# A transformer block on one core: batch 0 of the attention reordered on four engines, and five smaller moves

## The chip, the cores and the metric

The kernel runs on one core of a Trainium2 chip. The core has a matrix engine (TensorE, PE in the profile), three elementwise engines (VectorE = DVE, ScalarE = ACT, GpSimd = POOL), a queue that only issues DMAs (SyncE = SP), and 16 DMA engines. Each engine works through its own list of instructions in order, and the engines meet only at semaphores. The metric is the device time in microseconds of one execution. Time before: 365.74 us, median of 3 runs (365.56 to 366.65).

## The reference: what is computed

```python
# x: (8, 128, 512); 32 query heads, 8 key/value heads of 16, I = 1376
h = einsum('bsi,boi->bso', x as (4, 256, 512), weight[adapter_ids])   # here: one adapter matrix per batch of 128
q, k, v = h @ wq.T, h @ wk.T, h @ wv.T ; q, k = rope(q), rope(k)
scores = q k^T / 4, causal; softmax; out = attn v ; x = x + out @ wo.T
y = x @ W.T + b + 2 * (x @ A[slot]) @ B[slot]                          # LoRA of rank 16
ffn: g, u = qlinear(y); x + qlinear(silu(g) * u)                      # 4-bit weights plus a rank 32 part
```

With 128 tokens to a batch, the chunk selection of the reference keeps every causal key, so it falls away. Results are kept to fp32 accuracy: most operands are split in a high and a low part (`hi`, `lo`), and one product of two such is three matmuls (`split3`: hi*hi, hi*lo, lo*hi).

## The kernel before, in words

The 8 batches are worked in two halves (`i` = 0, 1) of four batches (`b` = 0 to 3) of 128 tokens. In a half a "pair" `h` is two batches. The stages of a half, as the PE runs them:

- `condition(b)` (L1072): 16 blocks of adapter weights times inputs. In half 0 adapter 0 comes in four DMAs (semaphores `s_w0[k]`) and the others in one each (`s_wc[b]`), all issued by SP.
- `project(h, t)` (L1096): keys (t = 0), the four query groups (t = 1 to 4) and values (t = 5) of pair `h`. Two of them share a PSUM bank (`PROJ_BANK`) and raise `s_proj`. Then DVE does `rotate(h, n)` (L810: times sine, times cosine, shuffle), POOL `rope_sum(h, j)` (L684), ACT `q_hi` and `q_pair` (together `q_both`, L503), POOL `q_lo` (L691), and SP packs the parts into `q4` and `k4` (`pack_hi`, `pack_lo`).
- Row maxima. Scores are first computed for the maxima alone (`scores`, L1119), in the order of the list `ORDER`: for each batch "late 0", "late 1" and "early", two pieces each, then "max" and, for b < 2, "vt". DVE reads each piece (`maxima`, L840), PE transposes the result (`turn_max`), and `store_shift` (DVE for batch 1, ACT for the others) writes it to `shift`, from where DMAs put it as extra rows into `q4`. In the code `read_next` and `issue_next` go down that list. "vt" transposes the values.
- Attention, in `batch(b, after)` (L1254). `scores_turned(s)` makes the scores of one key/value head again, turned and with the shift built in (a `pair` is two of them). ACT takes the exponential (`exps`, L582), POOL masks it (`affine_select`, L746), and PE multiplies with ones (`sums`, L1193) and values (`values`, L1178), four heads at a time in the four column groups of the array. ACT copies the values out (`evacuate`), DVE makes reciprocals of the sums, `normalise` multiplies, and `attention_hi` and `attention_lo` split the result into `att`. The last batch does this per query group (L953 to L959 on DVE, L606 on ACT, L757 on POOL).
- `project_out(h, o)` (L1281): output block `o` (of four) of pair `h`, 12 matmuls.
- The second linear layer (`second`, L1309), in four steps k of 12 matmuls, with the LoRA product `x @ A` in 16 matmuls (L1321) ahead of step 2, each batch into its own 32 columns of the array. DVE turns these into `lorah` (L977, L980), which the last step uses (L1333, L1334).
- The feed-forward layers, 11 + 6 weight chunks (L1348 to L1392), then the next half.

All orders are written out by hand. In batch 0 the exponentials of ACT are interleaved with the remaining work of pair 1 (its `q_both`, its masked keys `k_masked`, and `v_rows`), and so are the selects of POOL with `rope_sum` and `q_lo` of pair 1, and the PE's batch 0 with `project(1, 5)`. `keep_warm` (L1060) runs two matmuls whose result nobody reads.

## Time and profile before

| what | value |
|---|---|
| runs | 365.74 us median of 3 (365.56 to 366.65) |
| profiled execution | 365.47 us, of which 363.4 us are the span from the first to the last instruction |
| PE busy | 346.1 us (95%) |
| DVE, ACT, POOL busy | 231.3, 169.6, 151.3 us (64%, 47%, 42%) |
| DMA | 46.82 MB, mean 129 GB/s |
| mean granted PE clock | 0.995 |
| chain that ended last | PE 72%, POOL 6%, DVE 6%, DMA 5%, ACT 5%, SP's queue 3% |

The busy shares say that PE has some 17 us in which nothing runs on it. The chain of waits says more: it is followed back from the last instruction and shows at each place which engine the end depended on. It leaves PE at the start (DMA), and in the two attention stages, about 44 to 96 us and 220 to 255 us. In the rows below, a line such as `50.15 0.41 DVE L860 ... [0.56 <-PE bank L1158]` is: start, duration, engine, line, operation, output and input; in brackets the idle time ahead of it and what ended it.

### The profile page before, as it was taken

The page shows a single profiled execution, that of the slowest core. Times are in us where ns is not written, and L with a number is a line of the kernel's source. Part 1 is how long each engine was busy: PE and PEld are TensorE (multiplying, and loading weights), DVE is VectorE, ACT ScalarE, POOL GpSimd, SP SyncE. Part 2 cuts the span into 40 slices and gives each one's busy share as a digit, 9 for nine tenths or more (in the row PEclk, how much of TensorE's full clock was granted, in tenths as well). Part 3 has the DMA queues.
Part 4 walks back from the last instruction along what each step waited for, and adds up shares of the span by engine and source line. Part 5 has one row for each costly group of instructions (what it writes and reads, how often), then busy time and mean ns, then how long its engine had stood idle before and what let it go on. Part 6 is the DMA issues. An engine that isn't in the chain of part 4 may idle for free.

```text
span 363.4 us, 5609 instructions
## 1 busy us (share of the span) xinstructions
PE 346.1 (95%) x2049; PEld 260.8 (72%) x2049; DVE 231.3 (64%) x358; ACT 169.6 (47%) x321; POOL 151.3 (42%) x167
## 2 busy tenths in 40 slices
PE   7899989899999999999999998889999999999995
PEld 3888833238788888888899985332798888888884
DVE  0166858767775599993431677695643658999524
ACT  0458266666522576663000617666520346777300
POOL 7127876864920033332033617777391003333400
PEclk9999989999999999999999999999999999999999
DMA  7954232470323334335085333333203333334003
GB/s 277 396 240 166 83 119 84 193 243 2 138 93 117 116 124 149 133 123 197 0 251 213 101 119 118 103 118 92 87 0 117 115 115 116 117 118 132 11 1 115
DMA packets 22636, 46.82 MB, mean 129 GB/s; under 512 B 2514, under 2 KB 13906, under 8 KB 21202
## 3 DMA queue, kind: packets, MB, share of 16 engines
q1 hardware_dynamic: 22034, 44.97, 35.7%
q10 hardware_dynamic: 576, 1.51, 1.2%
q8 instruction: 16, 0.26, 0.3%
q14 instruction: 10, 0.08, 0.1%
HBM read 36.37 MB, written 2.10 MB: 106 GB/s over the span
## 4 chain that ended last, share of the span: by engine, by line
PE 72%; POOL 6%; DVE 6%; DMA 5%; ACT 5%; SPq 3%; issue 2%; ACTq 0%; DVEq 0%; POOLq 0%
PE bank L1357 11%; PE bank L1358 11%; PE bank L1056 7%; PE bank L1057 6%; PE bank L1058 6%; PE bank L1388 5%; PE bank L1387 5%; PE bank L1199 3%; PE bank L1078 3%; DMA slots<-in_proj_w_dram 3%; DVE nrm L871 3%; POOL ring L746 3%; PE bank L1362 3%; ACT ring L582 2%; DMA stage<-in_cond_w_dram 2%
## 5 line engine op out<-in xcount | busy, mean ns | idle before, releaser
L1358 PE MATMUL bank<-arena,wf 128*128 128x512 f32 x176 | 69.0, 392 | 0.0
L1357 PE MATMUL bank<-arena,wf 128*128 128x512 f32 x176 | 68.9, 391 | 0.0
L746 POOL TENSOR_SCALAR_AFFINE_SELECT ring<-ring 128x512 f32<-128x512 f32 x64 | 41.0, 666 | 18.8 <-ACT ring L582 18.5
L582 ACT ACTIVATE ring<-bank 128x512 f32<-128x512 f32 x64 | 34.4, 594 | 16.0 <-PE bank L1175 14.3
L625 ACT ACTIVATE wf<-stage 128x512 fp32r<-128x512 int32 x32 | 19.9, 630 | 46.1 <-PE bank L1362 41.5
L769 POOL TENSOR_TENSOR xc<-slots,xc 128x512 fp32r<-128x512 f32 x8 | 11.0, 1373 | 72.2 <-ACT xc L642 72.2
L1357 PEld LDWEIGHTS bank<-arena,wf 128*128 128x128 f32 x176 | 33.0, 188 | 7.4
L1358 PEld LDWEIGHTS bank<-arena,wf 128*128 128x128 f32 x176 | 33.0, 188 | 7.3
L851 DVE TENSOR_REDUCE mx<-bank 128x4 f32<-128x512 f32 (+1 forms) x48 | 30.7, 682 | 10.3 <-PE bank L1149 7.8
L1013 DVE SCALAR_TENSOR_TENSOR slots<-slots 128x512 f32<-128x512 f32 x22 | 34.6, 1574 | 0.8
L871 DVE RECIPROCAL nrm<-bank 128x128 f32<-128x128 f32 x32 | 28.5, 926 | 9.8 <-PE bank L1199 9.8
L769 POOL TENSOR_TENSOR arena<-slots,arena 128x512 fp32r<-128x512 f32 x14 | 19.0, 1357 | 32.8 <-ACT arena L642 32.8
L1056 PE MATMUL bank<-xc,projw 128*128 128x256 f32 x96 | 28.7, 299 | 0.8 <-DVE projw L799 0.7
L1058 PE MATMUL bank<-xc,projw 128*128 128x256 f32 x96 | 27.0, 281 | 0.0
L1057 PE MATMUL bank<-xc,projw 128*128 128x256 f32 x96 | 26.9, 281 | 0.0
L1002 DVE TENSOR_SCALAR wf<-stage 128x512 fp32r<-128x512 int32 x34 | 14.1, 420 | 18.2 <-PE bank L1388 10.9
L1175 PEld LDWEIGHTS bank<-arena,k 64*128 64x128 f32 x64 | 6.9, 186 | 23.6 <-ACT ring L582 15.6
L807 DVE TENSOR_TENSOR xc<-bank,xc 128x512 fp32r<-128x512 f32 x8 | 5.5, 692 | 26.2 <-ACT xc L479 26.2
L1388 PE MATMUL bank<-arena,wf 128*128 128x512 f32 x56 | 21.8, 390 | 0.0
L1387 PE MATMUL bank<-arena,wf 128*128 128x512 f32 x56 | 21.8, 389 | 0.0
L1056 PEld LDWEIGHTS bank<-xc,projw 128*128 128x128 f32 x96 | 18.1, 188 | 3.7 <-issue 3.1
L1025 DVE SCALAR_TENSOR_TENSOR slots<-bank,slots 128x512 f32<-128x512 f32 x22 | 15.2, 692 | 8.2 <-ACT slots L650 8.2
(146 smaller groups left out, 824.9 us busy)
## 6 DMA issues: line engine op xcount, KB each, us to landing
stage<-in_gu_q_dram SPq DMA_DIRECT2D x22, 512.0 KB, 3.5
stage<-in_dn_q_dram SPq DMA_DIRECT2D x10, 512.0 KB, 3.3
stage<-in_cond_w_dram SPq DMA_DIRECT2D x4, 1024.0 KB, 9.3
arena<-arena SPq DMA_DIRECT2D x32, 128.0 KB, 2.1
raw<-in_cond_w_dram SPq DMA_DIRECT2D x3, 1024.0 KB, 6.7
arena<-slots SPq DMA_DIRECT2D x16, 128.0 KB, 2.1
stage<-in_c_w_dram SPq DMA_DIRECT2D x2, 1024.0 KB, 5.1
out_dram<-slots SPq DMA_DIRECT2D x8, 256.0 KB, 5.1
```

The lines of the kernel that those rows point to most:

```text
L582: nc.scalar.activation(exps(i, s), bank[ST_BANK[(8 * b + n) % 3]][:, :], ACT.Exp, scale=QK_SCALE).then_inc(s_exp, 1)
L746: nc.gpsimd.affine_select(out=p, in_=p, compare_op=ALU.is_ge, fill=0.0, base=0, pattern=[[0, GROUPS], [1, S]], channel_multiplier=-1).then ...
L851: nc.vector.tensor_reduce(to, ps, AX_X, ALU.max).then_inc(s_max, 1)
L871: nc.vector.reciprocal(nrm[:, b % 2, S * j:S * j + S], bank[1][:, S * j:S * j + S]).then_inc(s_rec, 1)
L1013: nc.vector.scalar_tensor_tensor(out=u, in0=th, scalar=0.5, in1=u, op0=ALU.mult, op1=ALU.mult).then_inc(s_h, 1)
L1056: mm(ps, whi, xhi, start=start, stop=False)
L1057: mm(ps, whi, xlo, start=False, stop=False)
L1058: return mm(ps, wlo, xhi, start=False, stop=stop)
L1357: mm(ps[w][:, :], wt[:, w, k, :], xb[:, 0, k, :], start=(k == 0), stop=False)
L1358: mm(ps[w][:, :], wt[:, w, k, :], xb[:, 1, k, :], start=False, stop=(k == KB - 1))
L1387: mm(bank[4 + o][:, :], wt, hid(n, 0), start=(n == 0), stop=False)
L1388: last = mm(bank[4 + o][:, :], wt, hid(n, 1), start=False, stop=(n == I_TILES - 1))
```

## The change: what it does

1. Two adapter loads of half 0 (batches 1 and 2) become two DMAs of half the size each (`load_halves`), and `condition(1)` and `condition(2)` go through the inputs in the manner of batch 0, two output blocks at a time, so that the first half is enough to begin.
2. Batch 0 is reordered. PE: the "late 1" scores of batch 1 stand ahead of `project(1, 5)`, not behind. DVE: `rotate(1, 1)` stands behind the five next readings, the last of which is `store_shift(1)`. ACT: `q_both(1, 1)` stands behind the fourth exponential and not the second, `q_both(1, 2)` behind the sixth and not the fourth; `k_masked` moves ahead. POOL: `rope_sum(1, 1)` and `(1, 2)` stand ahead of the fifth select and not the third, `q_lo(1, 1)` and `rope_sum(1, 3)` ahead of the seventh, `q_lo(1, 2)` goes to batch 1. Two banks of `PROJ_BANK` change places, which moves PE's waits for `rotate` (`s_cos`).
3. In both halves the shift row of batch 3 is sent by two DMAs of SP instead of one of SP and one of ACT.
4. `project_out(0, 0)` runs inside batch 3, ahead of `values(3, 0)`, where `keep_warm(2)` was; `project_out(0, 1)` takes its old place ahead of `sums`.
5. The LoRA matmuls run with the batch as the inner loop, and DVE waits for all four batches before it begins.
6. On DVE one reciprocal fewer stands ahead of `attention_lo(1)`.

What stands on DVE in batch 0 of half 0 before, from the reading of the first "late" pieces of batch 1 (`TENSOR_REDUCE`) on; `nrm` is the sine product, the shuffle closes a `rotate`, `shift` is `store_shift(1)`:

```order
L851 TENSOR_REDUCE mx<-bank 128x4 [waits s_S] x2
L819 TENSOR_TENSOR nrm<-bank,table 128x512 [waits s_sw,s_proj]
L822 TENSOR_TENSOR slots<-bank,table 128x2x256
L831 STREAM_SHUFFLE slots<-nrm 128x512 [waits s_rope,s_sin]
L851 TENSOR_REDUCE mx<-bank 128x4 [waits s_S] x2
L851 TENSOR_REDUCE mx<-bank 128x2x4 [waits s_S] x2
L860 TENSOR_SCALAR shift<-bank 16x2x2x64 [waits s_mT]
L819 TENSOR_TENSOR nrm<-bank,table 128x256 [waits s_sw,s_proj]
L822 TENSOR_TENSOR slots<-bank,table 128x256
L831 STREAM_SHUFFLE slots<-nrm 128x256 [waits s_krope,s_rope,s_sin]
```

and after the change:

```order
L859 TENSOR_REDUCE mx<-bank 128x4 [waits s_S] x4
L859 TENSOR_REDUCE mx<-bank 128x2x4 [waits s_S] x2
L868 TENSOR_SCALAR shift<-bank 16x2x2x64 [waits s_mT]
L827 TENSOR_TENSOR nrm<-bank,table 128x512 [waits s_sw,s_proj]
L830 TENSOR_TENSOR slots<-bank,table 128x2x256
L839 STREAM_SHUFFLE slots<-nrm 128x512 [waits s_rope,s_sin]
L827 TENSOR_TENSOR nrm<-bank,table 128x256 [waits s_sw,s_proj]
L830 TENSOR_TENSOR slots<-bank,table 128x256
L839 STREAM_SHUFFLE slots<-nrm 128x256 [waits s_krope,s_rope,s_sin]
```

The whole of `rotate(1, 1)` (the three rows with 128x512 and 128x2x256) has moved from behind the second reading to behind the shift, which waits for PE's transpose of the maxima.

What stands on ACT there before; `ring` is an exponential, `arena` twice is one `q_both`, `wf` is `k_masked`, `slots` is `v_rows`:

```order
L582 ACTIVATE ring<-bank 128x512 [waits s_ST] x2
L494 ACTIVATE arena<-slots 128x256 [waits s_rope]
L499 ACTIVATE arena<-arena 128x4x64 [waits s_qhi]
L582 ACTIVATE ring<-bank 128x512 [waits s_ST] x2
L489 ACTIVATE wf<-khi,table 128x256 [waits s_khi] x2
L494 ACTIVATE arena<-slots 128x256 [waits s_rope]
L499 ACTIVATE arena<-arena 128x4x64 [waits s_qhi]
L582 ACTIVATE ring<-bank 128x512 [waits s_ST] x2
L509 ACTIVATE slots<-bank 128x256 [waits s_cos]
L489 ACTIVATE wf<-khi,table 128x256 [waits s_khi] x2
L494 ACTIVATE arena<-slots 128x256 [waits s_rope]
L499 ACTIVATE arena<-arena 128x4x64 [waits s_qhi]
```

and after:

```order
L591 ACTIVATE ring<-bank 128x512 [waits s_ST] x2
L497 ACTIVATE wf<-khi,table 128x256 [waits s_khi] x2
L591 ACTIVATE ring<-bank 128x512 [waits s_ST] x2
L497 ACTIVATE wf<-khi,table 128x256 [waits s_khi] x2
L502 ACTIVATE arena<-slots 128x256 [waits s_rope]
L507 ACTIVATE arena<-arena 128x4x64 [waits s_qhi]
L591 ACTIVATE ring<-bank 128x512 [waits s_ST] x2
L517 ACTIVATE slots<-bank 128x256 [waits s_cos]
L502 ACTIVATE arena<-slots 128x256 [waits s_rope]
L507 ACTIVATE arena<-arena 128x4x64 [waits s_qhi]
L502 ACTIVATE arena<-slots 128x256 [waits s_rope]
L507 ACTIVATE arena<-arena 128x4x64 [waits s_qhi]
```

Four exponentials instead of two now stand ahead of the first `q_both` (the second one here waits `s_rope`), and two of the three stand behind the sixth exponential.

```diff
@@ -31,7 +31,7 @@
 U_CHUNKS = W_CHUNKS - I_TILES % 2
-PROJ_BANK = ((4, 5, 6), (0, 7, 1))
+PROJ_BANK = ((4, 5, 6), (7, 0, 1))
@@ -228,6 +228,7 @@
         s_w0 = [sem(f"s_w0{n}") for n in range(KB)]
+        s_w12 = [sem(f"s_w12{n}") for n in range(4)]
@@ -306,6 +307,13 @@
+            def load_halves(b):
+                a = sp.value_load(ids_sb[0:1, b:b + 1], min_val=0, max_val=ADAPTERS - 1)
+                for c in range(2):
+                    at = slice(2 * H * c, 2 * H * c + 2 * H)
+                    sp.dma_start(adapter[b][:, at], cond_w[bass.ds(a, 1), :, at].rearrange("a p n -> p (a n)")
+                                 ).then_inc(s_w12[2 * b + c - 2], 16)
@@ -319,8 +327,8 @@
                                      ).then_inc(s_w0[k], 16)
-                    load_adapter(0, 1)
-                    load_adapter(0, 2)
+                    load_halves(1)
+                    load_halves(2)
@@ -360,7 +368,7 @@
                     sp.wait_ge(s_shift, i * NB + b + 1)
-                    for r in range(2 if b == 1 else 1):
+                    for r in range(2 if b % 2 else 1):
@@ -456,7 +464,7 @@
                           xT[0].rearrange("p k n -> p (k n)")).then_inc(s_x[0], 16)
-            act.wait_ge(s_wc[1], 16)
+            act.wait_ge(s_w12[1], 16)
@@ -518,9 +526,10 @@
                                          ACT.Copy, scale=-1.0).then_inc(s_shift, 1)
-                    act.wait_ge(s_shift, i * NB + b + 1)
-                    act.dma_start(f(q4[67:68, :, :, S * b:S * b + S]),
-                                  f(shift[8:16, b % 2, :])).then_inc(s_srow[b % 2], 16)
+                    if b % 2 == 0:
+                        act.wait_ge(s_shift, i * NB + b + 1)
+                        act.dma_start(f(q4[67:68, :, :, S * b:S * b + S]),
+                                      f(shift[8:16, b % 2, :])).then_inc(s_srow[b % 2], 16)
@@ -582,15 +591,15 @@
                         if b == 0 and n == 1:
-                            q_both(1, 1)
-                        elif b == 0 and n == 3:
...
                             k_masked(1, 1)
-                            q_both(1, 2)
+                        elif b == 0 and n == 3:
+                            k_masked(1, 2)
+                            k_masked(1, 3)
+                            q_both(1, 1)
...
                             v_rows(1)
-                            k_masked(1, 2)
-                            k_masked(1, 3)
+                            q_both(1, 2)
@@ -722,15 +731,14 @@
                     for n in range(NKV):
-                        if b == 0 and n == 2:
+                        if b == 0 and n == 4:
...
                             rope_sum(1, 2)
-                        elif b == 0 and n == 4:
+                        elif b == 0 and n == 6:
                             q_lo(1, 1)
-                        elif b == 0 and n == 6:
-                            q_lo(1, 2)
...
                         elif b == 1 and n == 0:
+                            q_lo(1, 2)
@@ -910,7 +918,6 @@
                     read(n)
-                rotate(1, 1)
@@ -934,6 +941,7 @@
                 read_next(5)
+                rotate(1, 1)
@@ -944,9 +952,9 @@
                 normalise(1)
-                reciprocals(2, (0, 1))
+                reciprocals(2, (0,))
                 attention_lo(1)
-                reciprocals(2, (2, 3))
+                reciprocals(2, (1, 2, 3))
@@ -971,7 +979,7 @@
                 for b in range(NB):
-                    dve.wait_ge(s_lh, i * NB + b + 1)
+                    dve.wait_ge(s_lh, i * NB + NB)
@@ -1078,15 +1086,20 @@
-                    if i == 0 and b == 0:
+                    if i == 0 and b < 3:
...
                             for k in range(KB):
-                                pe.wait_ge(s_w0[k], 16)
+                                if b == 0:
+                                    pe.wait_ge(s_w0[k], 16)
+                                else:
+                                    pe.wait_ge(s_w12[2 * b - 2 + k // 2], 16)
                                 for o in (first, first + 2):
-                                    block(o, k)
+                                    last = block(o, k)
+                                    if b == 1 and first and k == KB - 1:
+                                        last.then_inc(s_cond, 1)
                         return
-                    pe.wait_ge(s_wc[b], i * 16 + 16 if b else 16)
+                    pe.wait_ge(s_wc[b], i * 16 + 16 if b == 3 else 16)
@@ -1251,24 +1264,42 @@
+                def project_out(h, o):
+                    at = pair_tokens(h)
+                    if h == 0 and o == 0:
+                        if i == 0:
+                            pe.wait_ge(s_wolo, KB)
+                        pe.wait_ge(s_alo, i * LOW3 + 1)
+                        pe.wait_ge(s_alo2, i * LOW + 1)
+                    for j in range(GROUPS):
+                        if h:
+                            pe.wait_ge(s_alo, i * LOW3 + j + 2)
+                        last = split3(bank[4 + o][:, at], wow[:, 0, j, P * o:P * o + P], wow[:, 1, j, P * o:P * o + P],
+                                      att[:, 0, j, at], att[:, 1, j, at], j == 0, j == GROUPS - 1)
+                    if h:
+                        last.then_inc(s_wo, 1)
...
                     pair(b, 0)
-                    if b == 0:
-                        project(1, 5)
...
                     else:
-                        pe.wait_ge(s_cos, (2 * i + 1) * UNITS + 2)
+                        project(1, 5)
+                        pe.wait_ge(s_cos, (2 * i + 1) * UNITS + 1)
...
                     issue_next(after[2])
-                    if b > 1:
+                    if b == 0:
+                        pe.wait_ge(s_cos, (2 * i + 1) * UNITS + 2)
+                    elif b == 2:
                         keep_warm(2, S_BANK[0])
+                    elif b == 3:
+                        project_out(0, 0)
@@ -1278,30 +1309,16 @@
-                def project_out(h, o):
-                    at = pair_tokens(h)
-                    for j in range(GROUPS):
-                        if h:
-                            pe.wait_ge(s_alo, i * LOW3 + j + 2)
-                        last = split3(bank[4 + o][:, at], wow[:, 0, j, P * o:P * o + P], wow[:, 1, j, P * o:P * o + P],
-                                      att[:, 0, j, at], att[:, 1, j, at], j == 0, j == GROUPS - 1)
-                    if h:
-                        last.then_inc(s_wo, 1)
...
                 batch(3, (0, 0, 0, 0))
-                if i == 0:
-                    pe.wait_ge(s_wolo, KB)
-                pe.wait_ge(s_alo, i * LOW3 + 1)
-                pe.wait_ge(s_alo2, i * LOW + 1)
-                project_out(0, 0)
+                project_out(0, 1)
...
                 values(NB - 1, 1)
-                for o in range(1, KB):
-                    project_out(0, o)
+                project_out(0, 2)
+                project_out(0, 3)
@@ -1316,12 +1333,13 @@
                         pe.wait_ge(s_la, (i + 1) * 16 * NB)
-                        for b in range(NB):
-                            for kk in range(KB):
+                        for kk in range(KB):
+                            for b in range(NB):
...
                                           tile_position=(0, 32 * b))
-                            last.then_inc(s_lh, 1)
+                                if kk == KB - 1:
+                                    last.then_inc(s_lh, 1)
```

## Rows read from the trace of the kernel before

**Rows 1.** The chain of waits, half 0, batch 0 (start us, us, what).

```profile
44.74 0.59 ACT ring L582
...
45.40 0.48 POOL ring L746
...
46.63 0.71 POOL slots L689
...
47.36 0.42 ACT arena L494
...
48.23 0.97 ACT ring L582 x2
...
53.22 0.70 POOL slots L689
...
54.81 0.49 ACT ring L582
...
56.65 0.62 PE bank L1199
```

**Rows 2.** Timeline of DVE, 42 to 54 us (start us, us, engine, line, instruction).

```profile
43.90 0.68 DVE L819 TENSOR_TENSOR nrm<-bank,table 128x512 f32<-128x512 f32 x1
...
45.10 0.75 DVE L831 STREAM_SHUFFLE slots<-nrm 128x512 f32<-128x512 f32 x1
46.90 2.69 DVE L851 TENSOR_REDUCE mx<-bank 128x4 f32<-128x512 f32 x4 [1.05 <-PE bank L1149]
50.15 0.41 DVE L860 TENSOR_SCALAR shift<-bank 16x256 fp32r<-16x256 f32 x1 [0.56 <-PE bank L1158]
```

**Rows 3.** Timeline of PE, 46 to 52 us.

```profile
46.70 0.40 PE L1175 MATMUL bank<-arena,k 64*128 64x512 f32 x2
...
49.73 0.38 PE L1158 MATMUL bank<-table,mx 128*16 128x128 f32 x2 [0.47 <-DVE mx L851]
50.16 1.93 PE L1188 MATMUL bank<-ring,vpad 128*32 128x512 f32 x8
```

**Rows 4.** Windows: busy us (x) of PE, PEld, DVE, ACT, POOL; PEclk; DMA share; GB/s.

```profile
50.00:51.00 1.00, 0.95 (x7) 0.23 (x8) 0.85 (x3) 0.97 (x3) 0.71 (x2) 0.50 0.07 22
```

**Rows 5.** Timeline of ACT, half 1, batch 2.

```profile
243.68 0.68 ACTq L522 DMA_DIRECT2D arena<-shift  x1
244.46 0.60 ACT L563 ACTIVATE pv<-bank 128x512 f32<-128x512 f32 x1 [0.82 <-ACT shift L518]
```

**Rows 6.** Timeline of PE, half 1, batches 2 and 3.

```profile
245.16 1.06 PE L1188 MATMUL bank<-ring,vpad 128*32 128x512 f32 x8 [0.60 <-ACT pv L563]
...
251.49 0.61 PE L1063 MATMUL bank<-warm 128*128 128x512 bf16 x2
252.72 1.07 PE L1188 MATMUL bank<-ring,vpad 128*32 128x512 f32 x8 [0.62 <-POOL ring L746]
...
254.15 0.38 PE L1056 MATMUL bank<-xc,wow 128*128 128x256 f32 x1
...
255.76 0.64 PE L1199 MATMUL bank<-ring,ones 128*32 128x512 f32 x4
```

**Rows 7.** Timeline of POOL, half 1, last batch.

```profile
263.10 0.46 POOL L757 TENSOR_TENSOR xc<-nrm,xc 128x128 fp32r<-128x128 f32 x1 [0.73 <-ACT xc L606]
```

**Rows 8.** The chain of waits, half 0, second linear layer.

```profile
94.64 1.71 POOL arena L763
...
96.48 0.47 PE bank L1056
```

**Rows 9.** Timeline of PE, half 0, LoRA.

```profile
99.40 2.46 PE L1321 MATMUL bank<-xres,loraA 128*32 128x128 f32 x32
...
105.32 0.39 PE L1333 MATMUL bank<-lorah,loraBp 128*128 128x512 f32 x1
```

**Rows 10.** Timeline of DVE, half 0, LoRA.

```profile
104.61 0.36 DVE L980 SCALAR_TENSOR_TENSOR lorah<-lorah,table,bank 32x128 fp32r<-32x128 f32 x1
```

**Rows 11.** The chain of waits, start of half 0.

```profile
9.31 10.84 DMA slots<-in_proj_w_dram
```

## Prediction

> **What bounds the kernel now.** First the page's engine table: PE is busy for 95% of the span, so the end can only move by PE's own work or by the 17 us in which it has none. Then the chain of waits, to see where those lie. It leaves PE at the start of half 0 and through the attention of both halves, and batch 0 is the piece with the least PE in it: an exponential on ACT, a select on POOL, `rope_sum` on POOL, `q_hi` on ACT, exponentials again, a second `rope_sum`, the seventh exponential, and so to `sums(0, 1)` at 56.65 [rows 1]. Between the first exponential and these sums lie 11.9 us, and the rows name no piece of PE. ACT is held there because an exponential stands behind a `q_both`, which waits for a `rope_sum`. Then the timelines of DVE, PE, ACT and POOL, for the durations. Half 1 runs the same orders, so what is worked out for one half counts twice unless I say otherwise. Durations come from the profiled execution, 365.47 us: a span of 363.4 and 2.1 around it, 0.3 under the median of 365.74. I add to 365.47.
>
> **Batch 0 reordered (part 2 of the change).** This is the large term. I walk through half 0 from the first exponential at 44.74; nothing ahead of it changes its order.
>
> - PE: the late scores and `project(1, 5)` only change places, so the second pair of turned scores still comes at 46.70 [rows 3]. ACT has only `k_masked` ahead of it now, so exponentials 3 and 4 start about 0.5 behind the pair, at 47.2, where `q_both(1, 1)` held them until 48.23 [rows 1]. That is 1 us won, for two exponentials.
> - DVE: the late pieces, read at 46.90 behind `rotate(1, 1)` before [rows 2], are now read at about 45.3, just behind their scores, so the early scores on PE no longer wait for them. These follow the pair at 46.9 and take some 0.8 until DVE can begin (an estimate from the order of the matmuls; ends 0.6 and 1.2). Their two readings, 0.67 each (2.69 for four), run from 47.7 to 49.0. PE's transpose comes 0.14 behind a last reading (46.90 + 2.69 = 49.59, to 49.73), and DVE's shift 0.42 later, at 49.6; it takes 0.4 [rows 2, 3]. So `rotate(1, 1)` starts at 49.95; before, it started at 43.90 and took 1.95 (to 45.10 + 0.75). It ends at 51.9.
> - POOL and ACT: `rope_sum(1, 1)` follows at once, `q_hi` 0.73 later and the next exponential 0.87 after that (46.63, 47.36, 48.23 [rows 1]): the fifth is at 53.55. The selects start 0.66 behind it and two take 1.23 (44.74, 45.40, 46.63), `q_lo` takes 0.7 like `rope_sum`: the second `rope_sum` is at 56.15. The seventh exponential stood 1.59 behind it (53.22 to 54.81): 57.7. The sums stood 1.84 behind that: 59.55.
>
> So `sums(0, 1)` moves from 56.65 to 59.55: +2.9 us. ACT waited some 1.6 us for `q_hi(1, 1)` (two exponentials, 0.97, from 44.74, then nothing until 47.36), and now from about 49 until 52.7. DVE fitted that rotation into a gap before; now it idles in the gap. Behind the sums all engines follow in the old spacing: DVE's reciprocals wait for them, and the sums of batch 1 wait for the reciprocals. Queued behind the waits: on POOL select 5, on PE `values(0, 0)`, which now waits for the rotation's bank (51), but still comes ahead of the exponential that the next turned scores need. Two `q_lo` instead of one stand ahead of the ninth select, priced at 0, at most 0.7. SP packs the last of them 0.6 later in respect of everything else, for scores of batch 2: 0, at most 0.6. Cost: 2.9 per half. Ends: 1.4 (if the rotation starts 1.5 sooner than I have it) and 3.5.
>
> **Last shift by one queue (part 3).** ACT spends 0.68 on issuing the DMA at 243.68, and copies the values out only at 244.46; PE waited 0.60 for that copy alone [rows 5, 6]. Without the issue the copy can follow `store_shift`, and PE's wait goes, but no more, as PE is then busy with what stands ahead. What is late next are the exponentials of that batch, and they follow the copy. SP issues one DMA more, so one shift row lands about 0.7 later, for the scores of batch 3: cost 0, at most 0.7. Gain 0.6 per half, ends 0 and 0.7.
>
> **Output block inside batch 3 (parts 4 and 6).** Before, PE ran warm matmuls at 251.49, waited 0.62 for a select, and ran `values(3, 0)` at 252.72. A block of `project_out` takes 1.61 (254.15 to 255.76) [rows 6]. In the place of the warm matmuls it ends at 253.10, so these values, and the sums of batch 3, come 0.38 later. In exchange PE has 1.6 less to do behind the sums. But there it meets another wait: the sums start DVE's last reciprocals, and the last piece of `att` leaves POOL at 263.56 [rows 7]. Before, PE had sums, sums and values (about 1 each) and three blocks to do from 255.76, and came to the first block that needs this piece at about 263, just in time. With one block fewer it waits over 1 us. Of the work saved I count 0.15 in half 1. In half 0 even that is lost: POOL's string of low parts, which starts with the same piece of `att`, sets PE's restart at 96.48 [rows 8]. Net +0.38 in half 0 and +0.23 in half 1; ends -1.2 (were the reciprocals not in the way) and +0.4.
>
> **LoRA passes alternating (part 5).** Before, 32 matmul instructions of 128 columns took 2.46 us [rows 9]. `values` is the same kind of work with the column groups alternating: 8 of 512 columns, as many columns in all, in 1.07 [rows 6]. I take 1.2 us as gain, near that row; ends 0 and 1.4. In half 1 PE is the bound there and all of it counts. In half 0 `lorah` is the limit: its last operation ends at 104.97 and PE used it at 105.32 [rows 9, 10]. DVE is busy with other low parts until it begins, so waiting for all four batches costs nothing; it begins some 0.3 earlier at best, through the first block of pair 1. So 0.65 counts.
> The Trainium skill, "TensorE: Matmul & The Clock Gate", section "The mechanism", says that a weight load overlaps running matmuls only if their row groups differ. All LoRA tiles share the row groups, so by it each round would pay its load too, an estimate of 2.1 us for the passes; the gain would be 0.3 in each half and the time 1.2 us higher. The 1.07 of the `values` row speaks against it.
>
> **Adapter halves (part 1).** The path at the start is not the adapters but the last piece of the projection weights, whose DMA ends at 20.15 [rows 11]; ACT and DVE split it, and PE goes on. What PE gains in `condition(1)` it waits off there. Two more issues on SP push later loads back a little, for or against that piece. I take -0.2; ends -1.0 and +0.5.
>
> **Sum.** Half 0: 2.9 - 0.6 + 0.38 - 0.65 - 0.2 = +1.83. Half 1: 2.9 - 0.6 + 0.23 - 1.2 = +1.33. Together +3.16: 368.6 us.
>
> **Rivals.**
> - *The clock falls (slower still).* At 50 us the granted clock was 0.50, that is 1.2 GHz, after a stretch in which PE had waited for DVE, and `values(0, 0)` took 1.93 instead of 1.07 [rows 3, 4, 6]. Before, this lay beside the path of ACT and POOL and cost nothing. After, PE has some 6 us of gaps between 48 and 59.5, and if the lower level lasts into the sums and the scores behind them, PE's pieces on the path there (about 1 us of sums, 1.5 of scores and sums of batch 1, by the 1.07 of the row) nearly double: +1 per half, 370.6 in all. For it: the row. Against it: the mean granted clock of 0.995 says that it ended soon by itself.
>   The Trainium skill, same page, "HAM oscillation — how this bites in real kernels", describes short bursts with waits between them, at which the clock falls again each time; this is that case.
> - *The exponentials do not need the rotation so soon (faster).* If the two early exponentials and the earlier readings make up for the held ones, so that `sums(0, 1)` is not late, the other parts remain: 0.6 twice, -0.61 for the blocks, 0.65, 1.2 and 0.2, that is 2.6 us: 362.8. It turns where the reordering costs 1.3 per half. For it: all four engines wait in that batch, so an early release on one may move the others. Against it: select 5 and exponential 5 stand behind the rotation in their queues, and the shift ahead of it cannot be had before 49.6.
> - *The reordering costs about 1.3 per half* and the parts cancel: 365.5. It needs a rotation that starts by 48.4; the two early readings alone end at 49.0.
>
> **Numbers.** Forecast 0.60 (own range 367.6 to 369.6), clock 0.20, faster rival 0.12, cancelling 0.08. A measurement of this kernel tells about 0.3%, 1.1 us, from no change. Faster 0.11, same 0.09, slower 0.80. The range goes from 366.0, where half of the reordering's cost is gone, to 371.2, the clock case with a small LoRA gain.
>
> **What would show it.** On DVE in half 0, `rotate(1, 1)` behind the shift at about 49.9; on ACT one wait of over 3 us ahead of `q_both(1, 1)`; the seventh exponential 13 us behind the first and not 10; `sums(0, 1)` near 59.5. In batch 3 no wait of PE for the copied values, the first output block at full length ahead of `values(3, 0)`, and a wait for `att` at the first block of pair 1. LoRA passes of about 1.2 us, with a wait for `lorah` in half 0 and none in half 1. PE's restart at the start of half 0 still tied to the projection weights. The forecast is wrong if ACT waits less than 2 us for that `q_both`, or if the granted clock stays at 0.50 past the sums.

## The result: 371.4 us, slower by 1.6%

The changed kernel takes 371.40 us (median of 4 runs, 369.74 to 373.94) against 365.71 of the kernel before: a ratio of 1.0157, 95% interval 1.0111 to 1.0204. The forecast was 368.6 with a range up to 371.2, so the direction was right and the size was not: the time is 2.8 us above the forecast and 0.2 above the range. A second set of 6 runs gave 371.61 (ratio 1.0152, 1.0127 to 1.0176), so the distance is no accident of the first four.

The profiled execution of the changed kernel took 371.22 us, with a span of 369.16 and a mean granted clock of 0.981 (before: 363.44 and 0.995). Four moments can be found in every trace of this kernel, and they cut it into stretches that can be compared: the first exponential of a half (ACT, `ring<-bank`), its first reciprocal (DVE, `nrm<-bank`), which follows `sums(0, 1)`, the first reciprocal of batch 3, and the end. In us:

| stretch | before | after | difference |
|---|---|---|---|
| start to first exponential of half 0 | 44.73 | 46.95 | +2.22 |
| to first reciprocal (batch 0) | 13.05 | 16.04 | +2.99 |
| to first reciprocal of batch 3 | 24.71 | 24.68 | -0.03 |
| to first exponential of half 1 | 137.51 | 136.53 | -0.98 |
| to first reciprocal (batch 0) | 13.04 | 16.17 | +3.13 |
| to first reciprocal of batch 3 | 24.71 | 24.69 | -0.02 |
| to the end of the span | 105.69 | 104.10 | -1.59 |

The sum is 5.72, all of the difference between the spans. Batch 0 costs 6.1 us where 5.8 was forecast. The start costs 2.2 where a gain of 0.2 was forecast.

**Batch 0.** The chain of waits of the changed kernel, half 0 (start us, us, what); it answers to [rows 1]:

```profile
49.82 1.29 DVE mx L859 x2
...
51.24 0.39 PE bank L1171 x2
...
51.66 0.04 DVE shift L868
...
52.00 0.67 DVE nrm L827
52.67 0.61 DVE slots L830
...
54.01 0.74 POOL slots L698
...
54.77 0.42 ACT arena L502
...
55.63 0.49 ACT ring L591
```

In order of time: DVE reads the last two early scores, PE turns the maxima, DVE takes the shift and begins `rotate(1, 1)` at 52.00, then come `rope_sum(1, 1)`, `q_hi(1, 1)` and the fifth exponential. Before, the chain passed through the sum and `q_hi` too, but this rotation had ended long ahead [rows 1, 2]. The timeline of ACT shows what that does to the exponentials (in brackets: idle us before, and what ended it):

```profile
46.95 1.09 ACT L591 ACTIVATE ring<-bank 128x512 f32<-128x512 f32 x2 [0.97 <-PE bank L1188]
49.34 1.08 ACT L591 ACTIVATE ring<-bank 128x512 f32<-128x512 f32 x2 [0.51 <-PE bank L1188]
54.77 0.42 ACT L502 ACTIVATE arena<-slots 128x256 fp32r<-128x256 f32 x1 [3.56 <-POOL slots L698]
55.54 1.07 ACT L591 ACTIVATE ring<-bank 128x512 f32<-128x512 f32 x2
...
58.82 0.42 ACT L502 ACTIVATE arena<-slots 128x256 fp32r<-128x256 f32 x1 [1.19 <-POOL slots L698]
...
59.59 1.06 ACT L591 ACTIVATE ring<-bank 128x512 f32<-128x512 f32 x2
```

One wait of 3.56 us stands ahead of `q_both(1, 1)`, and the seventh exponential (59.59) comes 12.64 behind the first. PE has little to do meanwhile, and its clock falls. Windows of the changed kernel (busy us and count of PE, PEld, DVE, ACT, POOL; granted clock; DMA share; GB/s), to be read with [rows 4]:

```profile
54.00:56.00 2.00, 0.82 (x5) 0.18 (x1) 0.92 (x4) 1.20 (x3) 1.41 (x2) 0.67 0.01 4
56.00:58.00 2.00, 1.77 (x5) 0.96 (x7) 0.28 (x2) 1.60 (x5) 1.81 (x3) 0.50 0.40 135
58.00:60.00 2.00, 2.00 (x12) 0.31 (x10) 1.50 (x4) 1.15 (x3) 0.79 (x2) 0.50 0.22 70
60.00:62.00 2.00, 2.00 (x14) 0.99 (x14) 0.22 (x1) 1.42 (x4) 1.76 (x3) 0.62 0.42 143
```

**The start.** The chain of waits answers to [rows 11]:

```profile
10.90 10.59 DMA slots<-in_proj_w_dram
21.51 0.85 ACT projw L447
22.39 1.84 DVE projw L807 x2
...
24.36 0.36 PE bank L1064
```

The chain of the kernel before, same place:

```profile
20.17 0.86 ACT projw L439
21.05 0.97 DVE projw L799
...
22.15 0.36 PE bank L1056
```

Before, the path runs through the last of the four pieces (issued at 9.31, landed at 20.15). In the changed kernel the chain names the third piece (issued at 10.90, landed at 21.49), behind which ACT and DVE split the third and the fourth in a row. The fourth piece is issued at 11.56 and lands at 22.28, just before ACT ends the split of the third (22.36). What the trace has on its issue alone, before and after:

```profile
L325 SPq DMA_DIRECT2D slots<-in_proj_w_dram x1: 432/432/432, 9.3 to 9.3; - x1
...
DMA to landing us min/median/max: 10.8/10.8/10.8
```

```profile
L333 SPq DMA_DIRECT2D slots<-in_proj_w_dram x1: 738/738/738, 11.6 to 11.6; - x1
...
DMA to landing us min/median/max: 10.7/10.7/10.7
```

So, last piece against last piece, the issue is 2.25 us later, the landing 2.13 us later, and PE starts on the last block of weights 2.21 us later. PE starts 2.0 us behind the landing of the last piece in the kernel before and in eleven more of the eighteen profiles of this case, and 2.1 behind it in the changed kernel. The windows from 7 to 14 us, before and after, show the transfers at work (last number GB/s):

```profile
7.00:14.00 7.00, 5.76 (x43) 5.17 (x44) 0.00 (x0) 0.54 (x1) 0.12 (x1) 1.00 1.01 388
```

```profile
7.00:14.00 7.00, 5.08 (x32) 4.79 (x33) 0.00 (x0) 0.00 (x0) 0.12 (x1) 1.00 0.92 277
```

The DMA engines are busy for nearly all of it in both (1.01, 0.92) and move 388 GB/s before and 277 after, 0.78 MB less in these 7 us.

**The other parts.** The LoRA passes, half 0, timeline of PE [rows 9]:

```profile
104.58 1.08 PE L1338 MATMUL bank<-xres,loraA 128*32 128x128 f32 x32
110.21 0.50 PE L1351 MATMUL bank<-lorah,loraBp 128*128 128x512 f32 x1 [0.93 <-DVE lorah L988]
```

and the timeline of DVE ahead of that use [rows 10]:

```profile
104.22 1.73 DVE L791 TENSOR_TENSOR guB<-slots,guB 32x1408 fp32r<-32x1408 f32 x1 [2.17 <-ACT dnA L460]
105.98 1.50 DVE L792 TENSOR_TENSOR dnA<-slots,dnA 128x352 fp32r<-128x352 f32 x1
107.40 0.27 DVE L985 CAST lorah<-bank 32x128 fp32r<-32x128 f32 x1
...
109.80 0.36 DVE L988 SCALAR_TENSOR_TENSOR lorah<-lorah,table,bank 32x128 fp32r<-32x128 f32 x1
```

The passes fell from 2.46 to 1.08 us, but in half 0 PE then waits 0.93 for `lorah`, because DVE ends two other low parts first. In batch 2, ACT's copy follows the shift without an issue between [rows 5], in the timeline of ACT:

```profile
73.16 0.36 ACT L526 ACTIVATE shift<-bank 16x256 fp32r<-16x256 f32 x1
73.54 0.60 ACT L572 ACTIVATE pv<-bank 128x512 f32<-128x512 f32 x1
```

### The profile page after: what moved, and what is told of

The parts are those of the page before. It is cut to its first block, busy times and chain, and to the rows that moved or that the text cites. A ratio compares the mean times of both kernels' runs of the same rounds, so it can differ in the third digit from the quotient of the medians.

```text
span 369.2 us, 5607 instructions
## 1 busy us (share of the span) xinstructions
PE 346.8 (94%) x2045; PEld 259.9 (70%) x2045; DVE 231.6 (63%) x358; ACT 170.2 (46%) x321; POOL 150.6 (41%) x167
## 4 chain that ended last, share of the span: by engine, by line
PE 75%; DVE 11%; POOL 4%; DMA 3%; ACT 2%; SPq 2%; issue 2%; DVEq 0%; POOLq 0%
PE bank L1375 11%; PE bank L1376 11%; PE bank L1064 6%; PE bank L1406 5%; PE bank L1405 5%; PE bank L1065 5%; PE bank L1066 5%; PE bank L1086 5%; DVE nrm L879 4%; PE bank L1212 4%; DMA slots<-in_proj_w_dram 3%; PE bank L1380 3%; PE bank L1188 2%; DVE mx L859 2%; POOL ring L754 2%
## 5 line engine op out<-in xcount | busy, mean ns | idle before, releaser
L1188 PE MATMUL bank<-arena,k 64*128 64x512 f32 x64 | 18.7, 514 | 2.7 <-ACT ring L591 2.7
```

## The experiments

Ratios are against the kernel before on the same chip, with 95% intervals.

### Part 1 alone, part 2 alone, and the change without part 1

The edit of `a_no1` takes the first part back, that of `b_1` does it alone:

```
-                    load_adapter(0, 1)
-                    load_adapter(0, 2)
+                    load_halves(1)
+                    load_halves(2)
```

> The changed kernel with part 1 taken back: adapters 1 and 2 each come in one transfer again, all else as in the changed kernel. In the trace of the changed kernel TensorE starts on the projections behind the weights at 24.36 us, against 22.15 before (+2.21), and the last third of the projection weights lands at 21.49 against 20.15. Theory: the split adapters delay the projection weights, and the whole delay sits on the path. Then this kernel takes 371.4 - 2.2 = 369.2 us (368.7 to 369.9) and its PE line of the key projection starts within 0.4 us of 22.15. Rival: part 1 costs nothing (my forecast had -0.2 us for it), and the late start of that one profiled execution was only a slower transfer in it. Then the time stays at 371.4 (370.9 to 371.9), and the start is as late as in the changed kernel.

> The kernel before with part 1 alone: adapters 1 and 2 in two transfers each, 4 KB of each partition in one, TensorE working half by half on them in the first half of the kernel. Theory: the start of the projections moves from 22.15 us to about 24.4, and the time becomes 365.7 + 2.2 = 367.9 us (367.4 to 368.4). Rival (my forecast): the earlier half lets TensorE begin sooner, 365.5 us (364.7 to 366.2). A value in between (366.5 to 367.2) would say that part of the delay needs the other parts of the change.

(The first of these two texts sets the landing at 21.49 of the third piece against the landing at 20.15 of the last one; the last piece of the changed kernel lands at 22.28.)

`b_2` makes the moves of part 2 on the kernel before:

> The kernel before with part 2 alone: batch 0 of the attention reordered on TensorE, VectorE, ScalarE and GpSimd. In the two traces the way from the first exponentials to the first reciprocal grew from 13.05 to 16.04 us in half 0 and from 13.04 to 16.17 in half 1. Theory: this is part 2 and nothing else, so the time becomes 365.7 + 2.99 + 3.13 = 371.8 us (371.0 to 372.5). Rival: part of it comes through the other parts (output block, last shift, split adapters change what is late when batch 0 starts), and part 2 alone costs 4 us or less: 369.7 or below. Second rival: what I add up as the gains of parts 3 to 5 is not theirs, and part 2 alone costs more than 6.8 us.

Measured: part 2 alone 371.85 us (ratio 1.0188, 1.0155 to 1.0221), against 365.36. That is +6.5, within what its theory allowed, with 16.19 and 16.16 us in batch 0 of the two halves. Part 2 is the whole loss and more; what the other parts gain is in part eaten by part 1. Part 1 alone: 368.04 (1.0070, 1.0044 to 1.0096), +2.7, as its theory had it. But the changed kernel without part 1 ran at 370.54 (1.0160, 1.0126 to 1.0193), neither at 369.2 nor at 371.4: there part 1 seemed worth only 0.9 by the medians, and by the ratios (1.0160 without it, 1.0157 and 1.0152 with it) nothing. The second set of runs of the changed kernel was made to settle this. The theory was that part 1 costs 2.7 here too, so that the distance would be 7 to 8 us; it was 6.0, and the rival held, by which part 1 costs at most 1 us in this company.

The profile of part 1 alone shows another path at the start than the changed kernel's, in the chain of waits:

```profile
6.01 5.47 DMA raw<-in_cond_w_dram
...
11.53 8.04 PE bank L1086 x50
...
19.59 0.61 ACT xc L487
```

and in the windows:

```profile
7.00:14.00 7.00, 5.05 (x23) 4.45 (x24) 0.00 (x0) 0.00 (x0) 0.12 (x1) 0.66 0.98 280
14.00:20.00 6.00, 6.00 (x47) 6.00 (x46) 0.00 (x0) 2.32 (x3) 0.16 (x1) 0.82 1.01 395
```

Here PE worked on the adapters until 19.6 at a clock that was 0.66 and 0.82 in the mean, so the inputs were late, and ACT and DVE split the weights only behind them. But the transfers are no sooner: the rate is low here too (280 GB/s), and the last piece of weights lands at 22.84, 2.7 us later than in the kernel before. By the usual 2.0 us behind it PE would have started at 24.85; it started at 25.16. So in this profile, too, the late inputs account for 0.3 us only. Some 1 us of the late landing may not be part 1's: the first adapter load was issued at 3.94 in this run and at about 3.0 in all the others. The first exponential came at 47.75, and batch 0 of half 0 took 13.66 us and not 13.05, since a clock of 0.50 lasted into its sums.

### Row length, number of transfers, or TensorE's order

`b_rows` cuts the same loads across the partitions:

```
+                for c in range(2):
+                    at = slice(64 * c, 64 * c + 64)
+                    sp.dma_start(adapter[b][at, :], cond_w[bass.ds(a, 1), at, :]...)
```

> The kernel before with adapters 1 and 2 each loaded by two transfers, as in part 1, but cut across the partitions (64 partitions with 8 KB of each) and not across the columns (128 partitions with 4 KB of each); TensorE waits for both before it uses either, so no work is in another order. It tells apart why part 1 is slow. Theory H1, the number of transfers: SP issues two more ahead of the projection weights, which then are issued later (10.90 against 9.31 us for the third piece), and the queue is fed later. Then this kernel costs about what part 1 costs, 367.2 to 368.3 us, with projection weights landing near 21.5. Theory H2, the length of a row: 4 KB rows move more slowly than 8 KB rows (between 7 and 14 us the changed kernel moved 213 to 332 GB/s, the one before 352 to 412). Then this kernel is at 365.7 to 366.4, with weights landing near 20.2.

(This text compares the third piece of the changed kernel, issued at 10.90, with the last piece of the kernel before, issued at 9.31.) Measured: 369.87 us (1.0125, 1.0089 to 1.0162), +4.5, more than either theory allowed. In the windows the low rate lasts longer than with whole columns, 248 GB/s from 7 to 14 us and 227 from 14 to 20, where the other kernels are back at about 400:

```profile
7.00:14.00 7.00, 6.51 (x31) 6.35 (x32) 0.00 (x0) 0.00 (x0) 0.12 (x1) 1.00 1.03 248
14.00:20.00 6.00, 4.18 (x36) 3.83 (x34) 0.69 (x1) 2.92 (x4) 0.49 (x1) 1.00 0.99 227
```

The last piece of weights lands at 25.17, 5.0 us later than in the kernel before, and the clock fell to 0.50 behind PE's waits (28 to 30 us), so the first exponential came at 51.28. Transfers into 64 of the 128 partitions did worse here than either theory of the two; the run decides nothing between them, and two cleaner kernels followed. `b_tiny` only adds issues:

```
                     load_adapter(0, 1)
+                    sp.dma_start(spare[:, 0, :], ids).then_inc(s_spare, 16)
                     load_adapter(0, 2)
+                    sp.dma_start(spare[:, 1, :], ids).then_inc(s_spare, 16)
```

> The kernel before with two tiny transfers more on SP's queue ahead of the projection weights (the adapter numbers, some bytes each, into a row that nobody reads), one behind each of the loads of adapters 1 and 2, which stay whole. So SP has as many transfers to issue ahead of the projection weights as with part 1, but no row is shorter and no byte of weight moves otherwise. Theory H1, the number of issues: each costs SP some 0.6 us and the weights behind it come later, so the time rises by 1.5 us or more, to 367 or above (part 1 alone: 368.0 against 365.4). Theory H2, the shape of the rows: two more issues cost nothing, since the queue has megabytes waiting; 365.2 to 366.2 us.

`b_1cols` splits the loads by columns as part 1 does, and leaves PE's order:

```
+                    if i == 0 and b < 3:
+                        pe.wait_ge(s_w12[2 * b - 2], 16)
+                        pe.wait_ge(s_w12[2 * b - 1], 16)
```

> The kernel before with adapters 1 and 2 loaded in two transfers of 4 KB rows as in part 1, but TensorE waits for both and works in its old order. Part 1 whole cost 2.7 us (368.04 against 365.36), the same number of issues with rows left whole 0.6 (366.16 against 365.52). Theory: it is the loading, so this kernel is at 367.3 to 368.5. Rival: TensorE's work half by half is what costs (other order, other waits), and this kernel is at 365.5 to 366.5.

Measured: two more issues 366.16 us against 365.52 (1.0012, 0.9998 to 1.0026), +0.6, not clear of nothing; the theory that the issues are the cost (367 or more) falls. Split loads in the old order 366.53 against 365.62 (1.0032, 1.0004 to 1.0059), +0.9: at the upper edge of the rival (366.5), under the theory that it is all loading (367.3 or more). By the medians 1.8 of the 2.7 us would then come with TensorE's order by halves. That is not shown: the intervals of part 1 alone (+1.6 to +3.5) and of `b_1cols` (+0.1 to +2.2) overlap, and the traces point elsewhere. With the order by halves both halves of the inputs leave PE together, and DVE's first piece of `xc` started at 18.22 in the changed kernel, against 15.91 before. But in two more profiles with that order it started at 16.97 (the second of the changed kernel) and 17.19 (`a_rot`), no later than the 17.06 of `b_1cols`, and in all of them, the changed kernel included, PE started 2.0 to 2.1 us behind the landing of the last weights. In the profile of part 1 alone it was 2.3.

What the traces do show is the landing. The last piece of weights lands between 19.90 and 21.49 us in eight profiles with adapters 1 and 2 whole, and between 21.13 and 22.94 in eight with halves by columns, 1.3 later in the middle. In most of them the first exponential follows from it; in `b_2rot` and `b_tiny`, with whole adapters, PE started 2.9 and 3.1 us behind it.

The rate from 7 to 14 us tells the same in one number per profile. In nine profiles with adapters 1 and 2 whole it lies between 314 and 388 GB/s (the middle one 338), in eight with halves by columns between 276 and 319 (the middle 286 and 289). The ranges overlap a little. The two highest rates (388, 368) go with the earliest landings (20.15, 19.90), the three lowest (276, 277, 280) with the latest (22.94, 22.28, 22.84). The Trainium skill, "DMA: Bandwidth & Descriptors", section "Measured (HBM→SBUF, 128 partitions, SWDGE, issued from GpSimd)", advises transfers of at least 1 MiB for three quarters of the peak; part 1 cuts 1 MiB into two of 512 KiB. The rates here, from SP's queue, agree in direction. The scatter among the whole loads says that more than the size acts in this stretch, and what makes it was not settled.

### The place of one rotation

`a_rot` is the changed kernel, `b_2rot` part 2 alone, each with this line pair put back:

```
                 for n in (8, 9):
                     read(n)
+                rotate(1, 1)
...
                 read_next(5)
-                rotate(1, 1)
```

> The changed kernel with one step put back: VectorE rotates unit (1,1) directly behind its reading of the score blocks 8 and 9, as before, and not behind five more maxima. In the changed kernel that rotation ran at 52.00 us, 5.05 behind the first exponentials; GpSimd's sum waited 2.78 for it (54.01) and ScalarE's step for the queries 3.56 (54.77), and TensorE had 3.4, 2.0 and 1.7 us of waits for queries behind. Theory: this place on VectorE is the larger part of the +3 us per half, and putting it back gives 2.0 to 3.0 per half, so 366.0 to 367.6 us. Rival: ScalarE's and GpSimd's own new order (queries behind the fourth exponentials, the sum behind the fourth lower half) holds the work back just as long; then it gives less than 1 us per half, 369.6 or more.

> Part 2 alone on the kernel before, but with the rotation of unit (1,1) left at its old place on VectorE: the new order of TensorE, ScalarE and GpSimd in batch 0 by itself. Part 2 whole took 371.85 us against 365.36 (+6.5). Theory: without the late rotation the new order costs nothing or little, 365.4 to 366.8 us. Rival: the order of ScalarE and GpSimd costs most of it, 369 us or more. Between 367 and 369 the cost is shared.

Measured: 365.22 us (0.9991, 0.9965 to 1.0016) and 365.22 (0.9993, 0.9974 to 1.0012), the kernel before at 365.58. One line took 6.4 us off the changed kernel and 6.6 off part 2 alone, more than the upper end of the theory. In the trace of `a_rot` batch 0 takes 12.90 us in both halves, 0.14 less than before; all other new places together are a small gain there, and none that the times can tell from nothing. The timeline of ACT shows the wait gone:

```profile
55.06 0.42 ACT L502 ACTIVATE arena<-slots 128x256 fp32r<-128x256 f32 x1 [0.74 <-POOL slots L698]
```

0.74 us ahead of `q_both(1, 1)`, where the changed kernel had 3.56. Of all the moves on four engines the loss hangs on this one.

### What the clock is worth in batch 0

`a_warm` keeps the late rotation and fills PE's waits:

```
+                        bank_read(14)
+                        keep_warm(3, S_BANK[14 % 3])
...
+                        bank_read(15)
+                        keep_warm(7, S_BANK[15 % 3])
                         pe.wait_ge(s_cos, (2 * i + 1) * UNITS + 2)
...
+                        scores_turned(6)
+                        bank_read(16)
+                        keep_warm(5, S_BANK[16 % 3])
+                        scores_turned(7)
```

> The changed kernel with dummy products on TensorE in batch 0, where it waits: 3 ahead of the turning of the maxima, 7 ahead of the first values, 5 between its scores 6 and 7 (512 columns each, results unused). The late rotation stays. It asks what the clock is worth there: in the changed kernel the granted clock fell to 0.50 between 56 and 60 us and in the same place of half 1, and the sums took 1.93 us where they take 1.06 at full clock. Theory: the clock is a follower, the order's waits set the pace, and full clock gives 0.3 to 0.9 us per half (the kernel with part 1 taken back, partly at full clock there, took 15.73 and 15.88 us where this stretch else took 16.16): 369.8 to 371.0 us beside 371.6. Rival: the clock is the larger part of part 2's price, 369 us or less. Second rival: the dummy products delay the work behind them, 371.8 or more.

Measured: 371.70 us (1.0156, 1.0124 to 1.0188), between its theory (to 371.0) and the second rival (from 371.8): the time is that of the changed kernel. The trace shows why this is still an answer. The clock was full,

```profile
56.00:58.00 2.00, 1.82 (x7) 0.59 (x6) 0.28 (x1) 1.84 (x5) 1.23 (x3) 1.00 0.10 37
58.00:60.00 2.00, 1.65 (x15) 0.66 (x14) 1.11 (x4) 0.96 (x3) 2.00 (x4) 1.00 0.34 108
```

and batch 0 took 15.72 and 15.73 us, against 16.04 and 16.17 in the changed kernel and 16.08 and 16.16 in its second profile. The seventh exponential came 12.67 behind the first, as in the changed kernel (12.64), so the dummies delayed nothing up to there. So the clock is worth 0.3 to 0.4 us a half, as the theory said, and the order by itself costs 2.7 (15.73 against 13.05). That these 0.8 us don't show in the median is within the scatter of the start: in this profile the first exponential came at 48.30, in the others of the changed kernel at 46.95 and 45.73. Part of that is the clock again, which fell to 0.50 at the start in this run (25 to 27 us) and cost 1.5 us there. The rival that the clock is the larger part of the loss falls.

### Parts 3 to 6

> The kernel before with parts 3, 4, 5 and 6 (last shift by one queue, output block inside batch 3, LoRA passes alternating, reciprocals), neither split adapters nor reordered batch 0. The traces: from the first reciprocal to the first of batch 3 the kernel before took 24.71 us in either half, the changed one 24.68 and 24.69, so parts 3, 4 and 6 are worth nothing; from there to the end of the half the changed kernel was 0.14 us shorter in the first and 1.55 shorter in the second. Theory: 365.4 - 1.7 = 363.7 us (363.2 to 364.2). Rival, my forecast's terms: parts 3, 4 and 6 give 0.6 net and the LoRA passes 1.85, 362.9 us (362.4 to 363.1). Second rival: the second half's gain came with the later start of the half, and this kernel is at 365.0 to 365.6.

> The kernel before with part 3 alone (the last shift goes by SP's queue, so ScalarE issues no transfer there). From the first reciprocal to the first of batch 3 every kernel so far took 24.7 us, with or without parts 3, 4 and 6, where my forecast had -0.60 for part 3 and +0.38 and +0.23 for parts 4 and 6. Theory: ScalarE's issue was not the last wait there; GpSimd's masking of batch 2 ends at the same time, and part 3 alone leaves 24.7 us (24.6 to 24.8). Rival, the forecast's terms that cancel: 24.1 us in both halves.

> The kernel before with parts 4 and 6 alone (an output block ahead of the first values of batch 3, one reciprocal fewer ahead of VectorE's lower part of the output of batch 1). Theory: the block fits into a wait of TensorE behind GpSimd, so the stretch from the first reciprocal to the first of batch 3 stays at 24.7 us, and one block fewer behind it gives 0.1 to 0.2 us from there to the end. Rival, the forecast's terms that cancel: 25.0 to 25.1 us in this stretch.

Measured: all four parts on the kernel before 363.77 us (0.9962, 0.9940 to 0.9985), against 365.58: -1.8, the theory's -1.7. The stretch from the first reciprocal to that of batch 3, in both halves: 24.75 and 24.76 with all; 24.37 and 24.38 with part 3 alone (one run, 365.48); 25.09 in both with parts 4 and 6 alone (one run, 365.77). For both kernels my theory of "nothing" fell. For parts 4 and 6 the rival held (25.0 to 25.1); for part 3 the value lies between theory (24.7) and rival (24.1). The terms are there and cancel. Parts 4 and 6 cost 0.38 there, the forecast's number, since the block of `project_out` is longer than the wait that it fills. Part 3 gives 0.34 and not 0.60. Its chain of waits shows what is late next:

```profile
68.12 0.59 ACT ring L583
...
68.77 1.23 POOL ring L747 x2
70.00 1.24 POOL xc L742
71.24 2.81 POOL ring L747 x4
```

Before, ACT's issue and its copy `pv` stood here in the chain. Now POOL does: two selects, a piece of `xc` and four selects more, without a gap. The forecast looked for the next limit on ACT and PE and not on POOL.

Behind that point, from the last mark to the end of half 1, the kernel with parts 4 and 6 takes 105.47 us against 105.69 before, and the one with all 104.10. So the LoRA passes are worth 1.37 us in half 1. From the first reciprocal of batch 3 to the first exponential of half 1 the kernel with parts 4 and 6 takes 136.62 us and the one with all 136.50: 0.12 for the LoRA passes in half 0.

### Late weights and the clock

Among the 12 runs of `a_rot` four took 367.1 to 368.4 us at a mean clock of 0.989, and eight 363.9 to 365.3 at 0.990 to 1.0. The profiled run was one of the four. Its timeline of PE at the start:

```profile
22.95 0.36 PE L1064 MATMUL bank<-xc,projw 128*128 128x256 f32 x1 [0.88 <-DVE projw L807]
24.95 0.55 PE L1064 MATMUL bank<-xc,projw 128*128 128x256 f32 x1 [1.41 <-DVE projw L807]
```

and the windows behind it:

```profile
24.00:25.00 1.00, 0.05 (x1) 0.08 (x1) 0.89 (x2) 1.00 (x1) 0.00 (x0) 0.50 0.82 344
25.00:26.00 1.00, 1.00 (x5) 1.00 (x6) 0.00 (x0) 1.00 (x3) 0.00 (x0) 0.50 0.37 156
...
29.00:30.00 1.00, 1.00 (x7) 1.00 (x7) 1.00 (x4) 0.00 (x0) 0.00 (x0) 0.50 0.00 0
```

PE waited three times for weights, the clock fell to 0.50 (1.2 GHz) in the last wait and was still there at 29 to 30, with PE busy throughout: the first exponential came 25.10 us behind the last of these waits, against 22.59 in the changed kernel, whose clock stayed full there. In `a_warm` (waits of 0.92 and 1.37) and in `b_rows` the same happened and it came 24.1 behind. Late weights then cost twice. Two kernels fill the waits with dummy products:

```
                             if i == 0 and h == 0:
+                                if k:
+                                    keep_warm(2, 7)
                                 pe.wait_ge(s_projlo, k + 1)
```

> The changed kernel with VectorE's rotation at its old place and split adapters, plus two dummy products (512 columns) on TensorE ahead of each of the second, third and fourth block of projection weights, where it waits for them to be split. Without the dummies this kernel took 365.2 us in the middle, but its 12 runs fell into two groups, around 367.8 at a mean clock of 0.989 and from 363.9 to 365.4 at a higher one; in the profiled one TensorE idled 0.88 and 1.41 us ahead of the last two blocks and then had a clock of 0.50 from 24 to beyond 29 us, and the first exponentials came 2.5 us later behind that than in other kernels (25.10 against 22.59). Theory: late weights cost twice, by the wait and by the clock that falls in it; the dummies keep the clock, the slow group disappears, and the median is 364.6 to 365.4 with no run above 366.5. Rival: the slow group has another cause, and 3 or more of the runs stay above 366.5.

> The kernel with the rotation put back, split adapters and two dummy products ahead of each later block of projection weights, which ran at 365.24 us with 4 of 12 runs from 366.6 to 367.2 at a mean clock near 0.99, plus two dummy products ahead of each wait for a piece of adapter 0 and three ahead of each wait for a half of adapters 1 and 2, where TensorE idles up to 1.6 us between 6 and 14 us. Theory: in the slow group the clock fell in one of these earlier waits, as in the profile of part 1 alone (0.50 from 10 to 16 us); with dummies there too no run stays above 366.3 and the median is 364.2 to 365.0. Rival: the slow group comes from the transfers themselves, and 3 or more of 12 runs stay above 366.3.

Measured: `a_rotwarm` 365.24 us (0.9999, 0.9974 to 1.0024) with four runs of 12 still at 366.6 to 367.2 and a clock of 0.988 to 0.991: its theory falls, those waits alone are not it. `a_rotwarm2`, with dummies in the adapters' waits too, 365.13 (0.9990, 0.9972 to 1.0008), one run above 366.3 (367.02) and none below 0.993. The group shrank from four to one, where the theory wanted none and the rival three or more; the median stayed at that of `a_rot` (365.22), just above what the theory wanted (364.2 to 365.0). That fits a clock that makes the upper tail in the first 25 us and dummies that cost about what they save; with 12 runs each it is not proved.

### What beats both

> The changed kernel with two things taken back: adapters 1 and 2 whole (part 1) and VectorE's rotation of unit (1,1) at its old place. What is left is the new order of TensorE, ScalarE and GpSimd in batch 0, and parts 3 to 6. Theory: the terms add up: parts 3 to 6 alone gave 365.6 - 363.8 = 1.8 us, the new order without the late rotation 0.13 us per half in the trace (12.91 against 13.04 from the first exponentials to the first reciprocal), together 363.2 to 363.9 us. The same kernel with split adapters took 365.2, so part 1 then costs 1.3 to 2.0 us. Rival: part 1 costs nothing once batch 0 is back in order, and this kernel is at 365.0 or more.

Measured: 364.34 us (0.9963, 0.9943 to 0.9983) against 365.52, between the theory (to 363.9) and the rival (from 365.0), so neither held. The kernel with parts 3 to 6 alone had the same ratio (0.9962). Both are faster than the kernel before by 0.4%, and the new order of batch 0, even with the rotation in place, adds nothing on top that can be told. In its profile the clock fell in batch 0 of half 1, on the path this time; timeline of PE:

```profile
232.53 1.80 PE L1199 MATMUL bank<-ring,ones 128*32 128x512 f32 x8 [0.46 <-POOL ring L746]
```

These sums take 1.07 at full clock, and batch 0 took 13.63 us there against 12.91 in half 0; the stretch behind it was 0.7 longer too (25.47 against 24.76). It is one case of ten: in the nine other batches 0 with this order and the rotation in place that were profiled, the clock stayed full and they took 12.90 or 12.91. Against `a_rot`, which differs by part 1 alone, it is 0.9 us faster; the two intervals overlap, so on the changed kernel a cost of nothing is not excluded.

## Why the prediction failed, step by step

- **Adapter halves (part 1): the step that failed.** The forecast was -0.2 with ends -1.0 and +0.5. Between the two traces it is +2.2; between timed kernels +2.7 alone (interval 1.6 to 3.5), and in company 0.9 to 1.1 by medians whose intervals allow nothing. "What PE gains in `condition(1)` it waits off there" took the arrival of the last piece as given, and "push later loads back a little" was the mis-sized term: the last piece was issued 2.25 us later and moved from 20.15 to 22.28, with the rate between 7 and 14 us down from 388 to 277 GB/s. I had priced the two issues (measured at 0.6 in all) and not the transfer. PE starts on the last block of weights 2.0 to 2.1 us behind that landing before and after, so the landing is the whole loss at the start of this pair of traces. That the kernel before was profiled in an early draw [rows 11] adds to it: in eight profiles with whole adapters (before, `a_no1`, `b_2`, `b_2rot`, `b_345`, `a_best`, `b_3`, `b_46`) the first exponential lies between 44.49 and 46.09, before at 44.73. In the five profiles that have part 1 and no dummies ahead of batch 0 it came at 45.73, 46.95, 47.75, 48.30 and 50.05. My upper end of +0.5 was less than the scatter of 1.6 us of the whole adapters, which one trace could not show.
- **Batch 0 reordered (part 2).** Forecast +2.9 per half, measured +2.99 and +3.13. The rotation behind the shift was at 52.00 (5.05 behind the first exponential; forecast 5.2), the wait of ACT 3.56, the seventh exponential 12.64 behind the first (forecast 13). Up to the seventh exponential the mechanism and its times held, and putting the one line back showed that the loss hangs on it. That the total came so near the forecast is in part luck: 2.7 a half is the order (`a_warm`, at full clock) and 0.3 to 0.4 the clock, where the forecast gave all 2.9 to the order.
- **The clock.** I gave it 1 us a half as a rival; it fell as described, to 0.50 between 56 and 61 us, and is worth 0.3 to 0.4. PE's slow pieces there lie mostly beside the path: it slowed `sums(0, 0)` (1.93 us), and was full again for `sums(0, 1)` at 61.68 (1.06 us), so the sign that I had named against the forecast, a low clock past the sums, did not appear. In the kernel before it fell in batch 0 of half 0 and not of half 1, and both took 13.05.
- **Last shift (part 3).** Forecast -0.60, measured -0.34: mis-sized by 0.26, as POOL's selects are the next limit, which the forecast did not look for.
- **Output block (parts 4 and 6).** Forecast +0.38 and +0.23, measured +0.38 and +0.39 up to batch 3 and 0.2 back behind it in half 1. Right in size in both halves. The wait for the last piece of `att` is there, ahead of the first block of pair 1 in half 1 (270.91, behind POOL) [rows 7], but at 0.56 us and not over 1.
- **LoRA passes (part 5).** Forecast passes of 1.2 us, measured 1.08 in both halves. Half 1: forecast 1.2, measured 1.37. Half 0: forecast 0.65, measured 0.12. The limit was seen, but 0.3 of that came from DVE beginning sooner, and it does not: its low parts of other weights (1.73 and 1.50 us) end at 107.4, after the passes, and `lorah` is ready 5.57 us behind the first pass before and 5.58 after. The 2.1 us that I had worked out from the Trainium skill, "TensorE: Matmul & The Clock Gate", section "The mechanism", are not what happened: all these tiles share their row groups, and the passes took 1.08.
- **A gain that no part explains.** From batch 3 of half 0 to the first exponential of half 1 the changed kernel is 0.98 faster, where the LoRA passes give 0.12. Over all profiles the same stretch took 136.50 to 136.84 us in fourteen and 137.14 to 137.51 in four, before among them, whichever parts they had. In those four PE waits 0.28 to 0.62 us (before: 0.62) near the start of half 1 for a transfer of adapter weights, and in none of the fourteen. It is a chance wait and no effect of the change; with what follows it, it hid about 0.9 of the loss in this pair of traces.

By terms the profiled difference is 2.2 (start), 6.1 (batch 0), -0.7 (part 3), +0.6 (parts 4 and 6), -1.5 (part 5) and about -1.0 (chance wait, rest): 5.7. The forecast's sum, 3.16, is short by 2.4 in the first of these, by 0.3 in the second, by 0.5 and 0.4 in parts 3 and 5, and has 1.0 too much for want of the last. By timed kernels the loss of 5.7 to 6.0 is 6.5 (part 2), -1.8 (parts 3 to 6) and the rest, 1.0 to 1.3, for part 1, where the forecast had 5.8, -2.4 and -0.2. So part 1 is the largest miss by the medians, about half of the whole; each of these numbers is uncertain by about 1 us.

One end of the range was reckoned loosely as well: half of the reordering's 5.8 off 368.6 is 365.7, not 366.0.

Open is what makes the transfers of the first 20 us vary between executions of one kernel (314 to 388 GB/s with the same loads), whether the order by halves costs anything beside the transfers, and whether part 1 costs the changed kernel more than nothing.
